# First pair of a DLRM tower: eight features looked up by matmul, two more gathered, and another order of each step

## What was changed

The first pair looks up eight of the ten features. The other two (ten table blocks each) are gathered, for both tiles, between the gathers of tile 0 and of tile 1, into space that the layers use later; TensorE transposes them before the lookup of the seventh feature. Their tables are split after the first two one-hot features of step two have been made. Three groups of transposes of each pair's second tile, instead of one, move into the next step, behind or between the products of its first tile; the fourth lookup and the first tile's first transposes move behind the products of the second tile, and ScalarE's copies follow suit. The first layer's weights load after the ids of the next tile 1. The warm-up before the first lookup has 55 transposes instead of 25.

```diff
@@ -23,6 +23,9 @@
 KT = [ROWS[f] // KR for f in ONEHOT]
 KMAX = max(KT)
 PARTS = 2
+
+SKIP = 2
+NOH0 = NOH - SKIP
 RAW = 3
 IDA = 5
 EARLY = 2
@@ -41,11 +44,12 @@
 
 SHARE = [(0, 1), (2, 3), (4, 5), (6, 7), (8,), (9,)]
 NS = len(SHARE)
+NS0 = NS - 2
 SHARE_OF = {f: j for j, fs in enumerate(SHARE) for f in fs}
 
 PIECES = 2
 
-WARM = 25
+WARM = 55
 
 GS = P // 4
 YC = PAIR // 4
@@ -80,14 +84,15 @@
 
 def lookup_number(p, f):
 
-    return p * NOH + f
-
-
-def block_slot(f, half):
-    return (2 * f + half) % RING
-
-
-assert 2 * NOH % RING == 0 and len(SHARE_OF) == NOH and NS % 2 == 0
+    return f if isinstance(p, int) and p == 0 else p * NOH + (f - SKIP)
+
+
+def block_slot(p, f, half):
+    first = isinstance(p, int) and p == 0
+    return (2 * (f if first else f - SKIP) + half) % RING
+
+
+assert 2 * NOH % RING == 0 and len(SHARE_OF) == NOH and NS % 2 == 0 and SHARE[NS0][0] == NOH0
 
 
 def dlrm_tower(nc, ids, ids_t, ids_u, dense, tables, w1, b1, w2, b2, w3, out):
@@ -128,6 +133,8 @@
 
         raw = [sb(f"raw{i}", [KR, KMAX, D], fp32) for i in range(RAW - 1)]
         raw.append(h12[0:KR, :, :].rearrange("p c b -> p (c b)")[:, 0:KMAX * D].rearrange("p (t d) -> p t d", d=D))
+
+        extra = [h0[:, s, :].rearrange("p (f d) -> p f d", d=D) for s in range(2)]
         y = sb("y", [P, YC * NPAIR], fp32)
         w1s = sb("w1s", [P, KC, H1], fp32)
         w2s = sb("w2s", [P, H1 // P, H2], fp32)
@@ -164,6 +171,8 @@
         s_w1, s_w2 = sem("first_layer_loaded"), sem("other_layers_loaded")
         s_rows = [[sem(f"gathered{s}_{g}") for g in range(TG)] for s in range(2)]
         s_t, s_tf = sem("transposed"), sem("transposed_copied")
+        s_ex = [sem(f"extra_gathered{s}") for s in range(2)]
+        s_et, s_etf = sem("extra_transposed"), sem("extra_copied")
         s_g = sem("gram_done")
         s_zt, s_zd, s_z = sem("products_turned"), sem("products_repeated"), sem("inputs_packed")
         s_dense = [sem(f"dense_loaded{s}") for s in range(2)]
@@ -196,6 +205,8 @@
 
             def load_next_ids(p, s):
 
+                if isinstance(p, int) and p == 0:
+                    sp.wait_ge(s_ex[s], 16 * SKIP)
                 for g in range(TG):
                     sp.wait_ge(s_rows[s][g], gathered(p, g))
                 load_ids(p + 1, s)
@@ -216,18 +227,19 @@
             sp.wait_ge(s_idsu, 16)
             load_onehot_ids(EARLY, IDA, s_idb[0])
             load_table(4)
-            load_onehot_ids(IDA, NOH, s_idb[1])
+            load_onehot_ids(IDA, NOH0, s_idb[1])
             for f in range(5, 8):
                 load_table(f)
             load_next_ids(0, 0)
             for f in range(8, NOH):
                 load_table(f)
+
+            load_next_ids(0, 1)
             sp.dma_start(w1s[:, 0:KC - 1, :], w1[0:(KC - 1) * P, :].rearrange("(c p) n -> p c n", p=P)).then_inc(s_w1, 16)
             for a, b in ((0, LAST_WIDE), (LAST_WIDE, LAST)):
                 sp.dma_start(w1s[a:b, KC - 1, :], w1[(KC - 1) * P + a:(KC - 1) * P + b, :]).then_inc(s_w1, 16)
             sp.dma_start(b1s[:, :], b1).then_inc(s_w1, 16)
             sp.dma_start(b2s[:, :], b2).then_inc(s_w2, 16)
-            load_next_ids(0, 1)
             sp.dma_start(w2s[:, :, :], w2.rearrange("(c p) n -> p c n", p=P)).then_inc(s_w2, 16)
             sp.dma_start(w3s[:, :], w3).then_inc(s_w2, 16)
             with sp.Fori(1, NPAIR - 1) as p:
@@ -252,14 +264,25 @@
                             in_offset=bass.IndirectOffsetOnAxis(ap=idx[s][:, f:f + 1], axis=0),
                         ).then_inc(s_rows[s][g], 16)
 
+            def gather_extra(s):
+                pool.wait_ge(s_idx[s], 16)
+                for i in range(SKIP):
+                    f = ONEHOT[NOH0 + i]
+                    pool.indirect_dma_start(
+                        out=extra[s][:, i, :], out_offset=None, in_=tables[f][:, :],
+                        in_offset=bass.IndirectOffsetOnAxis(ap=idx[s][:, f:f + 1], axis=0),
+                    ).then_inc(s_ex[s], 16)
+
             for t in sorted(set(KT)):
                 pool.iota(rown_i[:, tcol[t]:tcol[t] + t], pattern=[[1, t]], base=0, channel_multiplier=t).then_inc(s_rowi, 1)
             pool.memset(ident[:, :], 0.0).then_inc(s_ident, 1)
             pool.wait_ge(s_ident, 1)
             pool.affine_select(out=ident[:, :], in_=ident[:, :], compare_op=ALU.not_equal, fill=1.0, base=0,
                                pattern=[[-1, P]], channel_multiplier=1).then_inc(s_ident, 1)
+            gather(0, 0)
             for s in range(2):
-                gather(0, s)
+                gather_extra(s)
+            gather(0, 1)
             with pool.Fori(1, NPAIR) as p:
                 for s in range(2):
                     gather(p, s)
@@ -281,7 +304,7 @@
                 for half in range(2):
 
                     wait(dve, s_used, n * 2 + (half + 1 - RING))
-                    slot = block_slot(f, half)
+                    slot = block_slot(p, f, half)
                     for i in range(KT[f] // 2):
                         t = half * (KT[f] // 2) + i
                         these = ide16[0:KR, f, :, 0] if first and f < EARLY else idb[0:KR, f, :]
@@ -323,13 +346,15 @@
             dve.memset(y[:, :], 0.0).then_inc(s_y, 1)
             dve.wait_ge(s_ids32, 16)
             dve.tensor_copy(ids16[:, :], ids32[:, :]).then_inc(s_ids16, 1)
-            for f in range(NOH):
+            for f in range(NOH0):
                 split_table(f)
                 if f == 0:
                     dve.wait_ge(s_rown, 1)
                 make_onehot(0, f)
             make_onehot(1, 0)
             make_onehot(1, 1)
+            for f in range(NOH0, NOH):
+                split_table(f)
             step(1, False)
             with dve.Fori(2, NPAIR - 1) as p:
                 step(p, False)
@@ -382,6 +407,9 @@
 
             def copy_layer(p, u):
                 act.wait_ge(s_m, p * 4 + (u + 1))
+                if u == 0:
+
+                    act.wait_ge(s_rest, NOH)
                 if u < 2:
                     for c in range(2):
                         ins = act.activation(h1[:, 2 * u + c, :], mb[u][:, c * PAIR:c * PAIR + PAIR], ACT.Relu,
@@ -401,30 +429,34 @@
             def first_step():
                 for s in range(2):
                     load_dense(0, s)
-                for f in range(NOH):
+                for f in range(NOH0):
                     if f == 0:
                         round_table(0)
                         round_table(1)
                     if f + 2 < NOH:
                         round_table(f + 2)
-                    if f > 0:
+                    if 0 < f <= TG + 2:
                         copy_transposed(0, (f - 1) // TG, (f - 1) % TG)
                     if f == SHARE[SHARE_OF[f]][-1]:
                         copy_lookups(0, SHARE_OF[f])
                     if f == IDA:
                         load_next_ids(1, 0)
-
-                act.wait_ge(s_rest, NOH)
+                    if f == NOH0 - 2:
+                        for s in range(2):
+                            act.wait_ge(s_et, s + 1)
+                            act.activation(emb_w[:, s, NG + NOH0:NG + NOH, :],
+                                           mb[s][:, 0:SKIP * P].rearrange("p (f b) -> p f b", f=SKIP), ACT.Copy).then_inc(s_etf, 1)
 
             def step(p, last):
                 load_next_ids(p, 1)
-                copy_transposed(p - 1, 1, 4)
+                for g in (2, 3, 4):
+                    copy_transposed(p - 1, 1, g)
+                copy_lookups(p, 0)
                 copy_transposed(p, 0, 0)
-                copy_lookups(p, 0)
                 copy_inputs(p - 1, 0)
                 load_dense(p, 0)
+                copy_lookups(p, 1)
                 copy_transposed(p, 0, 1)
-                copy_lookups(p, 1)
                 copy_inputs(p - 1, 1)
                 load_dense(p, 1)
                 copy_transposed(p, 0, 2)
@@ -437,13 +469,11 @@
                 copy_layer(p - 1, 1)
                 copy_transposed(p, 1, 0)
                 copy_lookups(p, 3)
+                copy_layer(p - 1, 2)
                 copy_transposed(p, 1, 1)
                 copy_lookups(p, 4)
-                copy_layer(p - 1, 2)
-                copy_transposed(p, 1, 2)
+                copy_layer(p - 1, 3)
                 copy_lookups(p, 5)
-                copy_layer(p - 1, 3)
-                copy_transposed(p, 1, 3)
 
             def copy_tile_layer1(c, s):
                 src = xb[c // 2][:, c % 2 * P:c % 2 * P + P] if s == 0 else lb[c]
@@ -459,7 +489,8 @@
                 step(p, False)
             q = NPAIR - 1
             step(q, True)
-            copy_transposed(q, 1, 4)
+            for g in (2, 3, 4):
+                copy_transposed(q, 1, g)
             copy_inputs(q, 0)
             for u in range(2):
                 act.wait_ge(s_l, u + 1)
@@ -490,10 +521,13 @@
                     pe.wait_ge(s_rest, f + 1)
                 if at == 0:
 
-                    wait(pe, s_xf, p * NS + (j - 1))
```

(37 more changed lines are left out.)

## The program it belongs to

```python
e = jnp.stack([tbl_0[ids[:, 0]], ..., tbl_26[ids[:, 26]]], axis=1)   # (2048, 27, 128) fp32
z = jnp.einsum('bnd,bmd->bnm', e, e)[:, i, j]                        # i < j: 351 products a row
h = jnp.concatenate([z, dense_ctx], axis=1)                          # (2048, 367)
h = jnp.maximum(h @ W_top1 + b_top1, 0.0)                            # (2048, 512)
h = jnp.maximum(h @ W_top2 + b_top2, 0.0)                            # (2048, 256)
y = h @ W_top3                                                       # (2048, 1)
```

## The kernel as it stood

| what | value |
|---|---|
| median of three runs | 388.87 us (386.71 to 388.94) |
| profiled execution | 390.47 us, span 388.2 us, mean granted clock 0.973 |
| TensorE matmul busy | 352.9 us, 91% |
| VectorE busy | 260.8 us, 67% |
| ScalarE busy | 168.5 us, 43% |
| GpSimd busy | 262.6 us, 68% |
| TensorE busy, 40 to 50 us | 4.40 us, granted clock 0.66 |
| TensorE busy, 200 to 300 us | 97.14 us, granted clock 1.00 |

### Its profile

How to read it: one execution, slowest core, us unless ns; L and a number is a source line. 1 busy time by engine, 2 the same in 40 slices (tenths; PEclk the granted TensorE clock), 3 DMA queues, 4 the chain that set the end, 5 groups by cost and what they waited for, 6 DMA issues and landing times.

```text
span 388.2 us, 15108 instructions
## 1 busy us (share of the span) xinstructions
PE 352.9 (91%) x6337; PEld 324.5 (84%) x6337; DVE 260.8 (67%) x771; ACT 168.5 (43%) x215; POOL 262.6 (68%) x280
## 2 busy tenths in 40 slices
PE   5758397999999999999999999999999999999976
PEld 4658396899888998899888998899888998889866
DVE  2898984695768765795767755795667755794031
ACT  2446441174425552284425552284425552184522
POOL 6778777777777777777777777777777777760000
PEclk9689799899999999999999999999999999999999
DMA  6997843232222323223232423222222323120000
GB/s 161 241 216 185 202 116 86 58 63 81 61 81 54 85 56 88 55 60 79 60 83 49 88 56 86 53 59 84 59 84 49 89 54 88 48 55 0 0 0 3
DMA packets 27048, 30.81 MB, mean 79 GB/s; under 512 B 10181, under 2 KB 21061, under 8 KB 27034
## 3 DMA queue, kind: packets, MB, share of 16 engines
q0 software_dynamic: 8704, 17.84, 17.4%
q1 hardware_dynamic: 6698, 8.01, 8.6%
q10 hardware_dynamic: 11632, 4.76, 5.6%
HBM read 30.55 MB, written 0.05 MB: 79 GB/s over the span
## 4 chain that ended last, share of the span: by engine, by line
PE 83%; DMA 5%; issue 4%; POOL 4%; ACT 3%; DVE 0%; ACTq 0%; POOLq 0%
PE xb L500 42%; PE gb L523 14%; PE mb L544 9%; PE tb L508 7%; PE mb L553 6%; DMA rows<-tbl,idx 4%; POOL rows L250 4%; ACT emb L353 2%; PE xb L622 1%; PE mb L535 1%; PE mb L563 1%; PE mb L648 1%; DMA idx<-ids 0%; PE tb L622 0%; PE gb L622 0%
## 5 line engine op out<-in xcount | busy, mean ns | idle before, releaser
L250 POOL DMA_INDIRECT rows<-tbl,idx x272 | 261.7, 962 | 84.4 <-issue 81.6
L288 DVE TENSOR_SCALAR onehot<-idb,rown 125x256 fp32r<-125x256 uint16 x688 | 213.0, 380 | 63.7 <-PE xb L500 62.1
L500 PE MATMUL xb<-onehot,tab 125*128 125x256 f32 x1408 | 194.2, 293 | 6.9 <-DVE onehot L288 3.8
L500 PEld LDWEIGHTS xb<-onehot,tab 125*128 125x128 f32 x1408 | 179.4, 197 | 10.8 <-issue 10.1
L361 ACT ACTIVATE emb<-tb 128x384 f32<-128x384 f32 (+1 forms) x80 | 85.6, 1070 | 64.3 <-PE tb L508 63.3
L353 ACT ACTIVATE emb<-xb 128x512 f32<-128x512 f32 (+1 forms) x48 | 50.2, 1046 | 79.8 <-PE gb L523 48.5
L523 PE MATMUL gb<-emb 128*32 128x27 f32 x4096 | 54.4, 196 | 7.3 <-issue 2.7
L523 PEld LDWEIGHTS gb<-emb 128*32 128x32 f32 x4096 | 45.5, 109 | 17.0 <-issue 10.6
L508 PE MATMUL tb<-ident,rows 128*128 128x128 f32 x272 | 45.8, 285 | 15.0 <-DMA rows<-tbl,idx 14.0
L508 PEld LDWEIGHTS tb<-ident,rows 128*128 128x128 f32 x272 | 32.1, 143 | 21.8 <-DMA rows<-tbl,idx 15.1
L297 DVE STREAM_TRANSPOSE zrow<-gb 128x864 f32<-128x864 f32 x16 | 17.3, 1083 | 41.1 <-PE gb L523 41.1
(11 more groups left out here) (46 smaller groups left out, 68.2 us busy)
## 6 DMA issues: line engine op xcount, KB each, us to landing
idb<-ids_u ACTq DMA_DIRECT2D x14, 320.0 KB, 6.7
rows<-tbl,idx POOLq DMA_INDIRECT x272
raw<-tbl SPq DMA_DIRECT2D x4, 448.0 KB
raw<-tbl SPq DMA_DIRECT2D x3, 560.0 KB
h<-tbl SPq DMA_DIRECT2D x2, 448.0 KB
h<-tbl SPq DMA_DIRECT2D x1, 560.0 KB
w1s<-w SPq DMA_DIRECT2D x1, 512.0 KB, 8.9
w2s<-w SPq DMA_DIRECT2D x1, 512.0 KB
```

The lines of the kernel that those rows point to most:

```text
L250: pool.indirect_dma_start(out=rows[s][:, j, :], out_offset=None, in_=tables[f][:, :], in_offset=bass.IndirectOffsetOnAxis(ap=idx[s][:, f:f ...
L288: ins = dve.tensor_scalar(onehot[slot][:, i, :], these, rown[:, tcol[KT[f]] + t:tcol[KT[f]] + t + 1], None, ALU.is_equal)
L500: ins = pe.matmul(dst, tab[f][:, part, t, :], onehot[slot][:, i, :], start=(t == 0 and part == 0), stop=(t == KT[f] - 1 and part == PARTS ...
```

## Timing with the edit

The kernel now needs 1.5% less time.

| kernel | median | lowest to highest | runs |
|---|---|---|---|
| before | 388.67 us | 386.51 to 390.74 us | 20 |
| changed | 385.63 us | 379.18 to 389.97 us | 20 |

The ratio of changed to before is 0.9852, 95% interval 0.982 to 0.9885: faster by about 1.5%. The profiled execution of the changed kernel, 389.97 us, was the longest of its twenty. Its span of 388.1 us is as long as the 388.2 us of the profile before, so the trace is read here by stages and not by its span.

A forecast was written before the change was run, and what follows sets the result against it. The prediction took TensorE to set the end, except in the first pair, where it waits for gathers and one-hot blocks. Sum: 388.9 - 2 - 1 - 1 = 384.9 us, range 380.0 to 390.5.

The forecast's parts named there:

- a shorter first pair: First pair: 40 matmuls fewer gain 4.8 us, one lookup behind the gathers 0.7; transposes cost 0.5, later gathers 3; net gain 2 us.
- a quieter step two: Beginning of step two, after the first pair: less disturbed, so 1 us gained.
- the order of a step: Steady steps: lookup four covers 2.6 us in seven waits for ScalarE, copies cost about 0.1 us a step; net gain 1 us.
- the loss in the tail: Tail: two groups are copied just before the second tile's products with no lookup to cover them, costing 1 us.

## Review

### Why the number was right and the sum behind it wrong

The prediction was 384.9 us; the median was 385.63 us, the ratio 0.9852. The three terms were 2 us from a shorter first pair, 1 us from a quieter step two and 1 us net from the order of a step (2 us in the steps, less 1 us in the tail). Only the loss in the tail came out at its size. That the total fits is luck.

**The main cause is the order of the repeated step.** With only that order put back the kernel took 391.33 us, against 382.2 us for the changed kernel and 388.4 us for the one before on the same chip; a step took 43.72 us again instead of 42.57. The changed step saves 1.18 us, 7.1 us over six steps. The prediction saw the mechanism (a lookup now covers ScalarE's copy, 0.4 us of waiting a step) but priced it by the idle time of the waits alone. A break costs more than its wait: at full clock sixteen lookup matmuls take 1.9 us in a stream of other full-width work and 2.16 to 2.18 us as the first behind a wait or behind products. With the fourth lookup alone put back between two halves of the products, the step took 0.6 us more, while the waits for ScalarE show as 1.6 us in five times over the whole run. The Trainium skill, "TensorEngine Tiling (Array Packing)", Key Properties, says that changing the tiling mode drains TensorE. The products here use 32 columns and the lookups 128, and the extra 0.15 to 0.25 us of what follows each series of products are in line with it, but behind a plain wait the same 0.25 us appears, and no run here separates the two.

**The first pair's matmuls were saved and then waited for.** The 40 matmuls, 4.8 us by 2.40 us for twenty, did go. Four extra gathers moved the issue of those of tile 1 back by 5 us, as forecast. The prediction took the landing to shift with the issue, less 2 us for the weights that no longer load beside it, to 48.5 us with one lookup behind it. It did not come so. Before, the first group of tile 1 was there by 35.3 us and the second, last issued at 36.3 us, landed at 45.6 us after a wait of 7.2 us. Now already the first group, last issued at 35.2 us, landed at 46.5 us after a wait of 12.2 us, and two lookups stood behind it. From 26 to 34 us the gathers' queue moved 0.52 MB, from 34 to 42 us only 0.15 MB, though GpSimd started five more in that time after seven; in that second window a broadcast of ids (0.33 MB in 650 packets) and two tables load. The kernel before shows the same drop, 0.55 to 0.14 MB; what slows the gathers was not isolated. The products of step two began at 57.3 and 56.9 us in two executions, at 58.0 us in the one trace of before. In two other kernels with the same first pair they began at 53.6 and 53.9 us, after waits of 8.8 us, so the start varies by more than the forecast 2 us. Against a kernel with all ten lookups the gain is 384.12 to 382.2 us, in overlapping intervals: the forecast 2 us is possible, not shown.

**Step two did not become quieter but stopped for longer.** The prediction gave it 1 us. In the first pass through the step's code TensorE stopped once in the kernel before, for 2.56 us. In two executions of the changed kernel it stopped for 6.15 and 5.21 us and again for 1.95 and 1.12 us, always in the middle of a series of products. At each of these stops, and in every other kernel measured, a packet of the instruction queue moved 2 to 3.2 us before TensorE resumed. In the kernel before it moved as the stop began (62.5 to 63 us), in the changed one 3.6 to 4.1 us into it (65.5 to 66 us). The second layer's weights and the last of the first layer's now load at just that time (238 GB/s at the mean from 62 to 66 us). With all weights put off until the first tile's products of step two were done, the first stop was 1.81 us and the next, where they then loaded, 2.85 us. So the traces, one a kernel, say that loading weights lengthen the stop, but not by a fixed amount: with the fourth lookup put back, the weights loaded as late as in the changed kernel and the stop was 3.20 us. The Trainium skill, "Runtime: NRT & Kernel Launch", Instruction fetch mechanics, says that an engine's instructions come in blocks of 16 KiB by DMA while it runs, and that a crossing is mostly hidden. The packets here are of that size (0.02 MB), which points to a late refill, but in the first pass through the step it was not hidden, not even without weights in the queues (1.81 us).

The prediction left the clock out of step two. The granted clock was 1.00 before the long stop and 0.50 behind it, and sixteen lookups took 2.98 us there and 3.41 us behind the second stop, where full speed takes 1.9 us: 2.6 us, against 1.2 us behind the one stop of the kernel before (3.12 us). Behind a second stop of only 1.12 us the clock stayed at 1.00.

**The tail** lost what was said: two copies now stand ahead of the last products, with waits of 0.8 and 1.5 us where 1.2 us had been, 1.1 us net (forecast: 1).

The sum of 4 us came out by errors that cancel. Between the starts of products in the traces, set against the one trace of before, two executions of the changed kernel give: start of step two 0.7 and 1.0 us earlier (forecast 2); step two 5.8 and 3.2 us longer, although the new order saves some 1.2 us in it (forecast: 1 shorter); the six intervals from there to the last pair's products 6.1 and 6.3 us shorter (forecast 2); the rest 0.9 us longer (forecast 1). That adds up to the spans, 388.2 us before and 388.1 and 385.0 us after. These two executions took 389.97 and 386.88 us, both above the median, and no trace shows how the shorter ones are made up.

### What to carry to other kernels

Price a break in TensorE's stream in a repeated step by how much longer the next series takes, not by the idle time alone, and multiply by the steps: up to 0.4 us of waiting was 0.6 us a step here. A gather that replaces a lookup is paid where the next gathers land, so look at who waits for them. Keep bulk loads out of the time in which a loop body runs for the first time, or expect a stop there, and move them only where the next stop isn't lengthened instead. Here moving them shortened the stop and no gain in time could be shown.

### What the runs showed of the hardware that wasn't expected

- TensorE stops between two matmuls of one series on the first pass through code, for 1.81 us with no weights in the queues and for 3.2 to 6.15 us while weights loaded. A packet of the instruction queue moves 2 to 3.2 us before it resumes. The steady steps show no such stop.
- A queue of indirect gathers fell to under a third of its pace (0.52 to 0.15 MB in 8 us) beside one broadcast and two table loads, while all queues that carry data moved 0.86 MB in those 8 us, less than the 1.38 MB of the 8 us before. In the kernel before it fell as far (0.55 to 0.14 MB) beside 1.65 MB of other loads.
- The changed kernel's runs spread over 10.8 us, those of before over 4.2 us. Profiled executions with its first pair differ in the wait for the first gathers of tile 1 (8.8 to 12.2 us) and in the stop that follows (5.2 and 6.15 us in the unaltered kernel); which of the two makes a single run long stays open.
